# Quantised FFN on one core: butterfly blocks as path products on GpSimd, first up chunks read in stage two, weight products moved to stage three

## What was changed

The 16 blocks are no longer composed by matrix products. An entry of a composed block is a product of seven coefficients, one a stage; the host lays the coefficients out along these paths (no arithmetic, only selection) and GpSimd multiplies them up in twelve in-place tensor_tensor operations, of 32 to 1024 elements a partition for each of the two nets (4032 in all). Two tensors of 1 MB replace the 14 stage matrices of 512 KB. The room of the gate and up weights is kept through the FFN: its first half, free once stage one is over, takes the three read-back buffers, and the first three chunks of up are read there near the end of stage two, ahead of the last six spills. Of the 24 chunks VectorE codes three instead of six. The nine units that apply the blocks move from stage four to stage three, from chunk 12 on, one a chunk, with seven banks; stage four starts its w_down products with nothing between them.

```diff
-        wide = ExitStack()
-        w_hi = wide.enter_context(nc.sbuf_tensor("f0_w_hi", [P, 2, DC, HID0], F32R))
-        w_lo = wide.enter_context(nc.sbuf_tensor("f0_w_lo", [P, 2, DC, HID0], F32R))
+        w_all = sb("w_all", [P, 2, 2, DC, HID0], F32R)
+        w_hi, w_lo = w_all[:, :, 0, :, :], w_all[:, :, 1, :, :]
+        spent = [w_all[:, net, :, :, :].rearrange("p a c n -> p (a c n)") for net in range(2)]
+
+        NCH = 24
+        CW = FT * NT * P // NCH
+        NR = 3
+        uback = [spent[0][:, n * CW:(n + 1) * CW].bitcast(F32) for n in range(NR)]
+        u_flat = env["u_dram"].rearrange("p b f t -> p (b f t)")
+        u_back = [sem(f"u_back{n}") for n in range(NR)]
+        u_sent = [sem(f"u_sent{n}") for n in range(4)]
+
+        def fetch_up(sp, i):
+            sp.dma_start(uback[i % NR], u_flat[:, i * CW:(i + 1) * CW]).then_inc(u_back[i % NR], 16)
...
+                    if k == PREFETCH_AT and f == FT - 1:
+
+                        sp.wait_ge(prods, GATES)
+                        for i in range(NR):
+                            written = ORDER.index(i * CW // (2 * FT * T)) * FT + FT
+                            for n in range(NU):
+                                sp.wait_ge(u_sent[n], 16 * ((written + NU - 1 - n) // NU))
+                            fetch_up(sp, i)
...
-            mats = tmp("mats", [P, NM, HT, P])
...
+            UNITS = [("y", 2 * k) for k in range(HT // 2)] + [("bias", 0)] + [("z", 2 * k) for k in range(HT // 2)]
+            unit_bank = [X0, X1, S0, S1, O0, O1, T1]
+            UNITS_FROM = 12
+            DVE_CODES = [1, 9, 17]
+
+            def path(net, s):
+
+                if s == LOW - 1:
+                    return blocks[:, net, :, :]
+                at = HT * ((2 << s) - 2)
+                return early[:, net, at:at + HT * (2 << s)].rearrange("p (t m) -> p t m", t=HT)
+
+            def act_codes(i):
+
+                return i - sum(n < i for n in DVE_CODES)
...
-                u_in(0)
-                u_in(1)
-                for net in range(2):
-                    sp.dma_start(blocks[:, net, :, :], steps_dram[:, net, 0, :, :]).then_inc(first_in[net], 16)
-                for i in range(2, NCH):
+                    before = i - NR
+                    if before in DVE_CODES:
+                        sp.wait_ge(u_coded, DVE_CODES.index(before) + 1)
+                    else:
+                        sp.wait_ge(ucoded, act_codes(before) + 1)
+                    fetch_up(sp, i)
+
+                sp.dma_start(blocks[:].rearrange("p n t m -> p (n t m)"), bf["low_last"]).then_inc(last_in, 16)
+                for n in range(len(u_sent)):
+                    sp.wait_ge(u_sent[n], 16 * GATES // len(u_sent))
+                sp.dma_start(early[:], bf["low_early"]).then_inc(early_in, 16)
+                for i in range(NR, NCH):
                     u_in(i)
-                    if i % 2 == 0:
-                        mat(i // 2 - 1)
-                mat(len(CHAIN) - 1)
-                sp.dma_start(y[:], bf["w_exp_t"].rearrange("(t p) d -> p t d", p=P)).then_inc(y_in, 16)
-                sp.dma_start(z[:], bf["w2_dram"]).then_inc(y_in, 16)
-                sp.wait_ge(y_in, 32)
+                    if i == 5:
+                        sp.dma_start(y[:], bf["w_exp_t"].rearrange("(t p) d -> p t d", p=P)).then_inc(y_in, 16)
+                    if i == 7:
+                        sp.dma_start(z[:], bf["w2_dram"]).then_inc(z_in, 16)
+
+            @block.gpsimd
+            def _(pool):
+                pool.wait_ge(early_in, 16)
+                for s in range(1, LOW):
+                    if s == LOW - 1:
+                        pool.wait_ge(last_in, 16)
+                    for net in range(2):
+                        if s > 1:
+                            pool.wait_ge(composed[net], s - 1)
+                        before = path(net, s - 1)
+                        if net == 0:
+                            now = path(net, s).rearrange("p t (b m) -> p t b m", b=2)
+                            before = before.unsqueeze(2).to_broadcast([P, HT, 2, 1 << s])
+                        else:
+                            now = path(net, s).rearrange("p t (m b) -> p t m b", b=2)
+                            before = before.unsqueeze(3).to_broadcast([P, HT, 1 << s, 2])
+                        pool.tensor_tensor(now, before, now, ALU.mult).then_inc(composed[net], 1)
...
             @block.tensor
             def _(pe):
+                def unit(n):
+                    if n >= len(unit_bank):
+                        pe.wait_ge(unit_out, n + 1 - len(unit_bank))
+                    bank, (what, t0) = unit_bank[n % len(unit_bank)], UNITS[n]
+                    if what == "bias":
+                        for t in range(HT):
+                            last = pe.matmul(bank[:, t:t + 1], blocks[:, 0, t, :], y[:, t, D:D + 1], start=True,
+                                             stop=True)
+                    else:
+                        net, src = (0, y) if what == "y" else (1, z)
+                        for t in range(t0, t0 + 2):
+                            last = pe.matmul(bank[:, (t - t0) * D:(t - t0 + 1) * D], blocks[:, net, t, :],
+                                             src[:, t, 0:D], start=True, stop=True)
+                    last.then_inc(unit_prod, 1)
+
                 pe.wait_ge(d_max, 1)
                 spread_max(pe, 2, d_all)
-                for n, (s, net) in enumerate(CHAIN):
-                    pe.wait_ge(mat_in[n % NM], 16 * (n // NM + 1))
-                    if s == 1:
-                        pe.wait_ge(first_in[net], 16)
-                    else:
-                        pe.wait_ge(b_ready[net], s - 1)
-                    for t in range(HT):
-                        last = pe.matmul(bank_of[net][t // 4][:, t % 4 * P:(t % 4 + 1) * P], mats[:, n % NM, t, :],
-                                         blocks[:, net, t, :], start=True, stop=True)
-                    last.then_inc(b_summed[net], 1)
+                pe.wait_ge(composed[0], LOW - 1)
+                pe.wait_ge(y_in, 16)
+                for n in range(HT // 2 + 1):
+                    unit(n)
+                pe.wait_ge(composed[1], LOW - 1)
+                pe.wait_ge(z_in, 16)
+                for n in range(HT // 2 + 1, len(UNITS)):
+                    unit(n)
...
-                    if i % 4 != 1:
+                    if i not in DVE_CODES:
                         u_code(i)
                     act.activation(gcode[:, i % 2, :], part(i), ACT.Identity, scale=minus[:, 0:1]).then_inc(g2coded, 1)
 
-                def composed(s, net):
-                    act.wait_ge(b_summed[net], s)
-                    for k in range(2):
-                        last = act.activation(
-                            blocks[:, net, k * HT // 2:(k + 1) * HT // 2, :].rearrange("p t m -> p (t m)"),
-                            bank_of[net][k][:, :], ACT.Copy)
-                    last.then_inc(b_ready[net], 1)
-
+                def unit(n):
+                    act.wait_ge(unit_prod, n + 1)
+                    bank, (what, t0) = unit_bank[n % len(unit_bank)], UNITS[n]
+                    if what == "bias":
+                        act.activation(y[:, :, D], bank[:, 0:HT], ACT.Copy).then_inc(unit_out, 1)
+                    else:
+                        act.activation((y if what == "y" else z)[:, t0:t0 + 2, 0:D],
+                                       bank[:, :].rearrange("p (t d) -> p t d", d=D), ACT.Copy).then_inc(unit_out, 1)
+
+                for n in range(len(u_sent)):
+                    act.wait_ge(u_sent[n], 16 * GATES // len(u_sent))
                 act.wait_ge(d_scale, 6)
                 for i in range(NCH):
                     chunk(i)
-                    if i >= 4 and i % 4 < 2:
-                        composed(i // 4, i % 2)
-                for net in range(2):
-                    composed(LOW - 1, net)
+                    if 0 <= i - UNITS_FROM < len(UNITS):
+                        unit(i - UNITS_FROM)
...
-                    if i % 4 == 1:
-                        dve.wait_ge(u_coded, i // 4 + 1)
+                    if i in DVE_CODES:
+                        dve.wait_ge(u_coded, DVE_CODES.index(i) + 1)
                     dve.wait_ge(g2coded, i + 1)
                     dve.tensor_tensor(part(i), gcode[:, i % 2, :], ucode[:, i % 2, :],
                                       ALU.mult).then_inc(multiplied, 1)
-                    if i % 4 == 0:
+                    if i + 1 in DVE_CODES:
                         if i > 0:
                             dve.wait_ge(multiplied, i)
                         dve.wait_ge(u_back[(i + 1) % NR], 16 * ((i + 1) // NR + 1))
-                        dve.tensor_scalar(ucode[:, (i + 1) % 2, :], ubuf[(i + 1) % NR][:], codes[:, SU:SU + 1], None,
+                        if i == 0:
+                            for n in range(len(u_sent)):
+                                dve.wait_ge(u_sent[n], 16 * GATES // len(u_sent))
```

(100 more changed lines are left out.)

## The program it belongs to

```python
# quantised FFN (x is 4096 x 256, hidden 768)
x = act_qdq(x)                                  # scale = max|x| / 32767 over the whole tensor
up = act_qdq(x @ lpbq_dequant(w_up).T)
gate = act_qdq(x @ lpbq_dequant(w_gate).T)
sig = fixed_qdq_u16(jax.nn.sigmoid(gate))
gate = act_qdq(gate * sig)
o = act_qdq(gate * up)
return o @ lpbq_dequant(w_down).T

# butterfly FFN (hidden 1024, 10 stages; each stage mixes i with i ^ 2**stage by a 2 x 2)
h = jnp.einsum('bsd,dh->bsh', x, W_exp) + b_exp
h = butterfly(h, up_weights, D_HIDDEN)
h = jax.nn.gelu(h + up_bias, approximate=False)
h = butterfly(h, down_weights, D_HIDDEN)
y = jnp.einsum('bsh,hd->bsd', h, W_con) + b_con
```

## The kernel as it stood

| | |
|---|---|
| time, median of 3 runs (lowest to highest) | 1115.01 us (1113.98 to 1117.37) |
| span of the profiled execution | 1111.9 us |
| PE / DVE / ACT / POOL busy over the span | 87% / 71% / 56% / 21% |
| stage three, from its first read to the end of its barrier | 479.7 to 549.1 us |
| there: PE, DVE, ACT, POOL busy (480.0 to 549.1) | 37.6, 60.3, 56.9, 0.0 us |
| there: mean granted TensorE clock, DMA | 0.67, 320 GB/s |
| stage four's first w_down product starts | 555.4 us |

### Its profile

How to read it: one execution, slowest core, us unless ns; L and a number is a source line. 1 busy time by engine, 2 the same in 40 slices (tenths; PEclk the granted TensorE clock), 3 DMA queues, 4 the chain that set the end, 5 groups by cost and what they waited for, 6 DMA issues and landing times. The chain is left out here.

```text
span 1111.9 us, 20583 instructions
## 1 busy us (share of the span) xinstructions
PE 971.4 (87%) x6833; PEld 863.4 (78%) x6833; DVE 788.2 (71%) x1588; ACT 626.3 (56%) x1088; POOL 233.9 (21%) x424
## 2 busy tenths in 40 slices
PE   6589999998479997835699994999999998999998
PEld 5468888876358876625598983999999986999888
DVE  5358888873459988979969833677777777766672
ACT  4157777765267689969757633556556643322230
POOL 4223333311169000000004202111111104111210
PEclk9689999998689998957799996899999998999999
DMA  6745555561232157678613367755555620000101
GB/s 194 225 123 144 142 142 142 149 208 35 85 116 114 76 189 234 220 287 306 239 47 119 141 208 155 167 122 121 125 125 125 126 60 1 20 20 23 35 20 39
DMA packets 102807, 143.60 MB, mean 129 GB/s; under 512 B 42950, under 2 KB 76742, under 8 KB 100438
## 3 DMA queue, kind: packets, MB, share of 16 engines
q1 hardware_dynamic: 101830, 140.49, 43.8%
q10 hardware_dynamic: 608, 1.18, 0.5%
q0 software_dynamic: 304, 1.10, 0.3%
HBM read 76.30 MB, written 47.13 MB: 111 GB/s over the span
## 5 line engine op out<-in xcount | busy, mean ns | idle before, releaser
L41 PE MATMUL bank<-f_xt_hi,f_w_hi 128*128 128x512 f32 x320 | 129.8, 406 | 12.3 <-DMA f_xt_lo<-x_spill 9.1
L42 PE MATMUL bank<-f_xt_lo,f_w_hi 128*128 128x512 f32 x320 | 127.0, 397 | 0.0
L43 PE MATMUL bank<-f_xt_hi,f_w_lo 128*128 128x512 f32 x320 | 126.9, 397 | 0.0
L2644 ACT ACTIVATE f_h<-bank,f_b 128x512 f32<-128x512 f32 x64 | 43.4, 691 | 112.4 <-PE bank L43 64.5
L665 DVE TENSOR_REDUCE a_maxima<-bank 128x4 f32<-128x308 f32 x128 | 60.4, 472 | 39.6 <-PE bank L738 38.1
L41 PEld LDWEIGHTS bank<-f_xt_hi,f_w_hi 128*128 128x128 f32 x320 | 61.7, 193 | 28.3 <-DMA f_xt_lo<-x_spill 11.2
L599 ACT ACTIVATE a_prob<-bank 77x512 f32<-77x512 f32 x128 | 72.1, 588 | 16.9 <-PE bank L763 16.4
L760 PE MATMUL bank<-a_stack,a_kb 96*77 96x256 f32 x256 | 72.2, 305 | 1.1 <-ACT a_prob L599 0.6
L43 PE MATMUL bank<-f_w_hi,f_h_lo 128*128 128x256 f32 x256 | 72.4, 283 | 0.0
L42 PE MATMUL bank<-f_w_lo,f_h_hi 128*128 128x256 f32 x256 | 72.3, 282 | 0.0
L41 PE MATMUL bank<-f_w_hi,f_h_hi 128*128 128x256 f32 x256 | 72.0, 281 | 0.0
(11 more groups left out here) (317 smaller groups left out, 3073.6 us busy)
## 6 DMA issues: line engine op xcount, KB each, us to landing
u_spill<-f_ubuf SPq DMA_DIRECT2D x48, 256.0 KB, 2.5
f_uback<-u_spill SPq DMA_DIRECT2D x24, 512.0 KB, 6.0
a_stack<-a_queries SPq DMA_DIRECT2D x16, 512.0 KB, 4.9
a_q_max<-a_q_hi SPq DMA_DIRECT2D x30, 256.0 KB, 4.9
a_kb<-a_key_spill SPq DMA_DIRECT2D x96, 77.0 KB, 2.5
f_mats<-in_low_steps SPq DMA_DIRECT2D x12, 512.0 KB, 6.9
xres<-in_x SPq DMA_DIRECT2D x16, 256.0 KB, 4.3
a_queries<-a_q_hi SPq DMA_DIRECT2D x16, 256.0 KB, 3.6
```

Source lines behind the costliest of these rows:

```text
L41: nc.tensor.matmul(out, w_hi, m_hi, start=start, stop=False)
L42: nc.tensor.matmul(out, w_hi, m_lo, start=False, stop=False)
L43: return nc.tensor.matmul(out, w_lo, m_hi, start=False, stop=stop)
L2644: act.activation(h[:, n % 2, :], hbank[n % 4][:, :], ACT.Gelu, bias=b1[:, n:n + 1]).then_inc(h_ready, 1)
```

## A guess before measuring

VectorE was taken to bound stage three, and TensorE stage four behind its starting chain. Stage three -3, units -6.3, cold clock +3 and spills +0.5 sum to about -6 us, at 1109 us, range 1103 to 1114.

## Timing with the edit

Change in run time: -0.46%.

| | before | changed |
|---|---|---|
| median of 19 runs each (lowest to highest) | 1114.55 us (1106.6 to 1126.28) | 1107.9 us (1104.45 to 1116.07) |
| ratio, 95% interval | | 0.9954 (0.9935 to 0.9972) |
| span of the profiled execution | 1111.9 us | 1106.8 us |
| stage three, first to last instruction of its barriers | 69.4 us | 65.3 us |
| stage four, first w_down product to last addition to x | 108.1 us | 102.9 us |

The kernel became faster by 0.46% by the ratio (0.28 to 0.65), about 5 us; the medians lie 6.7 us apart. First the groups of stage three, 487.1 to 552.5 us: shapes xcount | busy us, mean ns | idle before.

A forecast was written before the change was run, and what follows sets the result against it.

The forecast's parts named there:

- Units out of stage four, -6.3 us: Start of stage four, where TensorE is the limit: the units stood in its stream for 2.7 and 3.6 us, so -6.3 us.
- cold clock +3 us: Start of stage four: TensorE now idles before it, so the first batch runs partly at 1.2 GHz, +3 us.
- GpSimd's path products take about 12 us and cost VectorE 3 us: Stage three: 4032 elements of path products take GpSimd about 12 us; a quarter, 3 us, is lost to VectorE.
- 1 us at the front and 2 us of waits, by the early reads and 5 MB of matrices less: Stage three: first product starts about 1 us earlier; without 5 MB of matrices some 2 us of later waits go.
- Codings, -2.2 us: Stage three: three codings fewer on VectorE save 3 x 0.75 = 2.2 us.
- the end of the stage, -0.7 us: End of stage three, which waited for ScalarE's last block copy: it comes 0.7 us earlier.
- Stage two +0.5 us: End of stage two: the earlier reads delay its last spills, +0.5 us.

## Looking back

### Why the prediction came true, and where its terms did not

The forecast was 1109 us, 6 us faster, in 1103 to 1114. Measured were 1107.9 us against 1114.55, a ratio of 0.9954 (0.9935 to 0.9972).

**The main cause of the gain is that unit products were taken out of TensorE's stream in stage four.** The nine units apply the composed blocks to the weights. Six of them stood between the first batches of w_down products, for 2.7 and 3.6 us at full clock. With the units alone put back, stage four rose from 102.9 to 106.2 us; with them put back into the kernel that reads up late, from 103.8 to 106.2 us. The times agree: in the first pair the ratio to before rose from 0.9954 to 0.999 (0.9949 to 1.0031), which its interval does not resolve by itself, and in the second from 0.9948 (0.9911 to 0.9985) to 1.001 (0.9986 to 1.0035), where the intervals do not overlap.

The second cause is the reading of the first three chunks of up in stage two: with only these reads put back, stage three took 69.5 us against 65.3, and stage two 88.5 against 90.7, so about 2 us of the gain are theirs by the stage lengths; the times alone do not resolve that. With both put back, what is left, the path products on GpSimd instead of the streamed matrices, showed no gain: ratio to before 1.001 (0.9986 to 1.0035). By the stage lengths, averaged over the kernels with and without each part: stage two +1.8, stage three -3.8, stage four -3.5, in sum -5.5 us, beside 6.7 us by the medians and 5.1 by the ratio.

The steps one by one:

- **Units out of stage four, -6.3 us, cold clock +3 us.** The net of this step was right, and so were both terms up to the fourth batch. The clock in the first 8.3 us of the stage's products was 0.62, between 1.2 and 2.4 GHz, and the first addition began 7.3 us behind the first product instead of 4.6. With TensorE kept busy by idle products up to the stage the first addition came after 4.6 us, so the cold clock costs 2.8 us. The fourth batch's addition came at 24.5 us with the units put back, at 21.2 in the changed kernel and at 18.5 with the clock kept up: -6.1 and +2.8. At the end of the stage the same three kernels stood at 106.2, 102.9 and 101.6 us: -4.6 and +1.3. So each term shrank on the way and the net stayed, which the forecast did not know. It also left out that three of the nine units had run ahead of the first w_down product, in time that TensorE would have idled, and had kept its clock up. The first w_down product started 4.6 us behind the scale with them and without them, so taking these three out saved nothing. What the kernel takes with only the other six moved was not measured. The rest of the profiled difference in this stage (5.2 us in all) is not the change's: with the units put back, alone or together with the reads, it took 106.2 us, and in the kernel before without its streamed matrices 106.6, not the 108.1 of the kernel before.
- **GpSimd's path products take about 12 us and cost VectorE 3 us.** The sizes were right and the conclusion was not. GpSimd took 14 us, and VectorE's 24 products 32.3 us instead of 29.3. But the stage did not pay for it: without the path products, VectorE's products were back at 29.3 us, its waits rose from 2.6 to 6.2 us, and the stage took 66.0 us instead of 65.3. In that part the read-back sets the pace (without the path products the DMA engines were 90% busy and VectorE 73% in the first 21 us), and the stalls fill time that would be waiting.
- **1 us at the front and 2 us of waits, by the early reads and 5 MB of matrices less.** The waits fell by 3.9 us, and the cause was misjudged. The forecast took all 12.3 us of ScalarE's waits for the read-back's; about 6 of them are the wait for the scale, which stayed. It gave 2 us to the smaller reads, but with the early reads undone VectorE waited 6.3 us again although no matrix was streamed. The two 1 MB loads of coefficients are issued together ahead of the fourth chunk, and its coding waited 3.6 us behind them; the matrices had come 512 KB at a time between the chunks. The kernel before with its matrices not streamed did get a shorter stage three (66.6 against 69.4 us). That the bunched loads and GpSimd used this up is read from the rows; no kernel tested it alone, nor the early reads beside streamed matrices.
- **Codings, -2.2 us, and the end of the stage, -0.7 us.** Right: VectorE's codings fell from 4.5 to 2.2 us, and its wait at the end from 1.4 to 0.3 us.
- **Stage two +0.5 us.** Too small: kernels with the early reads took 89.9 to 91.1 us for it, those without 88.3 to 89.2, on average 1.8 us more. Ahead of its last copy but one into the spill tiles ScalarE stood still for 1.45 to 2.28 us in all four kernels with early reads and not at all in the four others; VectorE's last chunks then came later. That copy needs the buffer whose spill was the first one queued behind the 1.5 MB of reads. This spill landed 6.8 us after its issue in the changed kernel, at 481.86 us, and the copy began at 481.93; in the kernel before it landed after 2.4 us.

So the total was right in part by luck. In stage three the forecast took 3 us of waits saved and 3 us lost to GpSimd for two things. They are the same time: with GpSimd at work the products are longer and the waits shorter, without it the waits stay at 6.2 us. Together they came to -0.9 us instead of 0, and the stage to -3.8 or -4.1 us instead of -3. Stage two came to +1.8 instead of +0.5 us, and these two errors went against each other.

The Trainium skill, SBUF — State Buffer, section "Who interferes with whom", says that a VectorE operation with two inputs in SBUF and a GpSimd operation that reads SBUF exclude each other, the second one waiting for the first to end, while on this chip a tensor_reduce is never held up. The trace agrees. GpSimd's two last products ran from 502.5 to 505.8 and from there to 508.9 us; the VectorE products begun at 504.64 and 507.93 us ended at 506.87 and 509.96, each 1.1 us after one of GpSimd's, which is about their own duration of 1.21 us; and every maximum between them took 1.21 us.

### What to carry to other kernels

Ask of each part of a change where its stage's limit lies at that moment: a stall of 3 us beside a read-bound stretch cost nothing, and 6.3 us of small products in a TensorE-bound stream cost 3.3 us net of the clock. Ask it of each piece, too: three of the nine units had stood in idle time ahead of the stage, where they cost nothing and kept the clock up. Saving bytes helps little if the loads that remain are bunched ahead of the first chunks; what helped was to fetch those chunks one stage earlier, and even that took back nearly half in the stage that had to carry it. When work leaves TensorE ahead of a stage that it bounds, subtract the slow start (2.8 us here at the first batch, 1.3 us at the stage's end) from the gain.

### What the runs showed of the hardware that was not expected

GpSimd's multiplication of 1024 fp32 elements a partition with a broadcast operand took 3.1 to 3.3 us beside VectorE, no more than its addition without a broadcast (6.27 us for two of 1028). By the exclusion above, these durations hold waiting too: GpSimd's two products began at 502.5 and 505.8 us, while VectorE's ran until 503.60 and 506.87, so, as an estimate from these rows, some 1.1 us of each were waiting and 2.0 to 2.2 us the product itself. Of the 2.8 us that a warm TensorE won in the first batch, the stage's end 100 us later kept 1.3 us, 0.5 after the filler's own delay. And the first attention, with the same code in every kernel, began its last update of x within 9.5 us from profile to profile (286.6 to 296.1 us), which is more than the whole effect studied.
